# x in four transfers, two of them behind K's halves; later loads held until tile 1 of x is in; orders and PSUM banks changed

### What is the reference?

```python
x = L0_attn_x                                  # (2, 512, 256)
xn = _layernorm(x, axis=-1)
# attention: 16 query heads, 4 key/value heads of 128, RoPE, then linear attention with elu + 1
q, k, v = xn @ Wq.T, xn @ Wk.T, xn @ Wv.T      # rotated: q, k
qf, kf = jax.nn.elu(q) + 1.0, jax.nn.elu(k) + 1.0
state = state + k_s[..., :, None] * v_s[..., None, :]   # causal, over the 512 positions
z = z + k_s
num = jnp.einsum('bhe,bhed->bhd', q_s, state)
den = jnp.einsum('bhe,bhe->bh', q_s, z)[..., None] + EPS
attn = (num / den) @ Wo.T
# ffn: weights rounded to -1, 0, 1 times their mean absolute value
up, gate = xn @ ternary(W_up).T, xn @ ternary(W_gate).T
ffn = (jax.nn.silu(up) * gate) @ ternary(W_down).T
return x + attn + ffn
```

### What does the change do?

Tile 0 and tile 1 of x are loaded alone, then K's halves, then tiles 2 and 3 of x; each has its own semaphore, and the queue issues the rope table and all later loads only once tile 1 of x has landed. TensorE starts with 9 warm-up matmuls in place of 12, turns tiles 0 and 1, runs fillers of 256 columns, and takes K for tiles 0 and 1 first, then 2 and 3. Tiles 2 and 3 are centred by ScalarE with the sign turned (and turned back when the transposed tile is read). The rope scales, the splits of the weights, the order of the heads (0, 2, 1, 3), the two halves of the feed-forward part (1, 0) and the banks are ordered anew on all engines; nothing else is computed than before. `total` of the second and third feed-forward matrix also waits until the total before it has been read.

The tables of banks and releases and the later parts of TensorE's and VectorE's orders are left out.

```diff
--- before.py
+++ after.py
@@ -31,67 +31,67 @@
...
 PROJECTED = [
-    "k0", "k3", "k2", "k1", "v1", "v3", "v2", "q0", "v0", "q1", "q2", "q3",
+    "k0", "k1", "k2", "k3", "v0", "v2", "v1", "v3", "q0", "q2", "q1", "q3",
 ]
 ROTATED = [
-    "k0", "k3", "k2", "k1", "q0", "q1", "q2", "q3",
+    "k0", "k1", "k2", "k3", "q0", "q2", "q1", "q3",
 ]
...
 FEATURED = [
-    "k0", "k3", "k1", "k2", "q0", "q1", "q2", "q3",
+    "k0", "k1", "k2", "q0", "k3", "q2", "q1", "q3",
 ]
 TURNED = [
-    "k3", "q0", "q1", "q2", "q3",
+    "k3", "q0", "q2", "q1", "q3",
 ]
...
-X_LOW = [0, 2, 3, 1]
-SCALED_ROPE = [0, 3, 1, 2]
+X_LOW = [0, 1, 2, 3]
+SCALED_ROPE = [0, 1, 2, 3]
...
-ON_ACT = []
+ON_ACT = [2, 3]
...
-WARM_UPS = 12
+WARM_UPS = 9
...
@@ -160,7 +160,8 @@
         def ps_total(i):
             return bank[:, 7, DM + i:DM + i + 1]
 
-        first_x_loaded, rest_x_loaded, rope_loaded = sem("first_x_loaded"), sem("rest_x_loaded"), sem("rope_loaded")
+        x_loaded = [sem(f"x_loaded{t}") for t in range(TILES)]
+        rope_loaded = sem("rope_loaded")
         first_loaded = [sem(f"first_loaded{half}") for half in range(CT)]
         w_loaded = [sem(f"w_loaded{i}") for i in range(W_CHUNKS)]
         t_loaded = [sem(f"t_loaded{i}") for i in range(3)]
@@ -261,6 +262,9 @@
 
         @block.sync
         def _(sp):
+            def load_x(t):
+                sp.dma_start(x_in[:, t], x[:, t * DM:(t + 1) * DM]).then_inc(x_loaded[t], 16)
+
             def load_first(half):
                 sp.dma_start(first_half(half), w_attn[W_K][:, half * KV:(half + 1) * KV]).then_inc(first_loaded[half], 16)
 
@@ -270,10 +274,13 @@
             def load_t(i):
                 sp.dma_start(t_raw[:, i], w_ffn[i]).then_inc(t_loaded[i], 16)
 
-            sp.dma_start(x_in[:, 0], x[:, 0:DM]).then_inc(first_x_loaded, 16)
-            sp.dma_start(flat(x_in[:, 1:]), x[:, DM:]).then_inc(rest_x_loaded, 16)
+            load_x(0)
+            load_x(1)
             load_first(0)
             load_first(1)
+            load_x(2)
+            load_x(3)
+            sp.wait_ge(x_loaded[1], 16)
             sp.dma_start(rope_all[:, TILES * HD // 2:], rope).then_inc(rope_loaded, 16)
             load_w(W_V)
             for g in Q_ORDER:
@@ -341,6 +348,8 @@
                 pe.wait_ge(abs_done[i], 1)
                 if i == 0:
                     pe.wait_ge(means_set, 1)
+                else:
+                    pe.wait_ge(scaled, i)
                 nc.tensor.matmul(ps_total(i), means, abs_sum[:, i:i + 1], start=True, stop=True).then_inc(total_done, 1)
 
             def sum_state(i):
@@ -451,92 +460,95 @@
             pe.wait_ge(warm_set, 1)
             warm_up(WARM_UPS)
             turn_x(0)
-            turn_x(3)
-            turn_x(2)
+            turn_x(1)
+            fill(6)
             high("k0", halves=(0,))
+            high("k1", halves=(0,))
+            fill(2)
+            high("k1", halves=(1,))
+            low_input("k1")
             high("k0", halves=(1,))
             low_input("k0")
+            low_weights("k0", last=True)
+            turn_x(2)
+            low_weights("k1", last=True)
+            turn_x(3)
+            high("k2")
+            low_weights("k2")
+            low_input("k2", last=True)
             high("k3")
-            turn_x(1)
-            high("k2")
-            low_weights("k3")
-            low_weights("k0", last=True)
-            high("k1")
-            low_input("k3", last=True)
-            low_input("k2")
+            high("v2")
+            high("v0")
+            low_input("v0")
+            low_input("v2")
+            low_input("k3")
+            low_weights("k3", last=True)
+            low_weights("v0", last=True)
             high("v1")
+            low_weights("v2", last=True)
             low_input("v1")
-            low_weights("k2", last=True)
+            low_weights("v1", last=True)
+            high("q0")
             high("v3")
-            low_weights("k1")
-            low_input("k1", last=True)
-            low_weights("v1", last=True)
             low_input("v3")
             low_weights("v3", last=True)
-            turn("k3")
-            high("v2")
-            high("q0")
-            low_weights("q0")
-            low_weights("v2")
-            low_input("v2", last=True)
-            low_input("q0", last=True)
-            high("v0")
-            high("q1")
-            low_weights("q1")
-            low_weights("v0")
-            low_input("v0", last=True)
+            low_input("q0")
+            low_weights("q0", last=True)
             high("q2")
             low_input("q2")
+            low_weights("q2", last=True)
+            high("q1")
+            sum_state(0)
+            turn("k3")
+            low_input("q1")
+            low_weights("q1", last=True)
+            total(UP)
+            turn("q0")
             high("q3")
-            low_input("q1", last=True)
-            low_weights("q2", last=True)
-            turn("q0")
+            turn("q2")
             low_input("q3")
-            total(UP)
-            sum_state(0)
-            turn("q1")
             low_weights("q3", last=True)
             sum_state(1)
+            turn("q1")
+            from_state(0)
             score(0)
-            turn("q2")
             total(GATE)
...
@@ -546,7 +558,7 @@
             v.memset(means, 1.0 / DM).then_inc(means_set, 1)
 
             def statistics(t):
-                dve.wait_ge(rest_x_loaded if t else first_x_loaded, 16)
+                dve.wait_ge(x_loaded[t], 16)
                 v.bn_stats(stats[:, t], x_in[:, t]).then_inc(stats_done, 1)
                 dve.wait_ge(stats_done, through(STATISTICS, t))
                 v.bn_aggr(moments[:, t], stats[:, t]).then_inc(moments_done, 1)
@@ -636,63 +648,61 @@
                 dve.wait_ge(y_done, 3 * KVH + CHUNKS)
                 v.tensor_tensor(out_t, ps_y, x_in[:, OWN], ALU.add).then_inc(out_ready, 1)
 
+            statistics(1)
             statistics(0)
             centre(0)
+            centre(1)
+            input_lo(0)
+            input_lo(1)
+            statistics(2)
             statistics(3)
-            statistics(2)
-            centre(3)
-            centre(2)
-            input_lo(0)
-            statistics(1)
-            centre(1)
             input_lo(2)
             input_lo(3)
-            input_lo(1)
             rotate("k0")
             add_sine("k0")
-            rotate("k3")
-            add_sine("k3")
+            rotate("k1")
+            add_sine("k1")
+            feature("k0")
             rotate("k2")
             add_sine("k2")
-            feature("k0")
-            rotate("k1")
-            add_sine("k1")
-            feature_turned("k3")
-            rotate("q0")
-            add_sine("q0")
+            rotate("k3")
             feature("k1")
             feature("k2")
+            add_sine("k3")
+            rotate("q0")
+            rotate("q2")
+            add_sine("q0")
+            add_sine("q2")
             rotate("q1")
+            rescale(UP)
             add_sine("q1")
-            rescale(UP)
-            rotate("q2")
             feature_turned("q0")
-            add_sine("q2")
+            feature_turned("k3")
+            feature_turned("q2")
+            rotate("q3")
+            add_sine("q3")
+            mask_scores(0)
             feature_turned("q1")
-            rotate("q3")
-            mask_scores(0)
+            normalise(0)
             rescale(GATE)
-            add_sine("q3")
...
@@ -769,57 +779,59 @@
                 s.activation(hid_t[:, 0, 4 * c:4 * c + 4], heads(ps(f"H{c}")), ACT.Copy, scale=scale[:, DOWN:]
                              ).then_inc(hid_hi, 1)
 
+            split_first(0)
             input_hi(0)
-            split_first(0)
+            input_hi(1)
             split_first(1)
+            centre(2)
+            centre(3)
+            input_hi(2)
             input_hi(3)
-            input_hi(2)
-            input_hi(1)
             split_w(W_V)
             split_w(W_Q)
+            clip("k0")
+            exponential("k0")
             split_w(W_Q + 1)
-            clip("k0")
+            values(0)
+            values(2)
             split_w(W_Q + 2)
+            clip("k1")
+            clip("k2")
+            exponential("k1")
+            exponential("k2")
             values(1)
-            exponential("k0")
+            split_w(W_Q + 3)
             values(3)
-            split_w(W_Q + 3)
+            abs_sums(UP)
             clip("k3")
+            read_state(0)
             exponential("k3")
-            clip("k2")
-            values(2)
-            exponential("k2")
-            clip("k1")
-            exponential("k1")
-            values(0)
-            abs_sums(UP)
             clip("q0")
             exponential("q0")
+            clip("q2")
+            exponential("q2")
             abs_sums(GATE)
+            split_w(W_O)
             clip("q1")
             exponential("q1")
             read_state(1)
-            read_state(0)
```

(138 more changed lines are left out.)

### What did one profiled run look like?

How to read it: one execution, slowest core, us unless ns; L and a number is a source line. 1 busy time by engine, 2 the same in 40 slices (tenths; PEclk the granted TensorE clock), 3 DMA queues, 4 the chain that set the end, 5 groups by cost and what they waited for, 6 DMA issues and landing times.

```text
span 60.3 us, 951 instructions; the slowest of 8 cores (59.1 to 60.3 us)
## 1 busy us (share of the span) xinstructions
PE 54.7 (91%) x318; PEld 44.4 (74%) x318; DVE 39.7 (66%) x84; ACT 40.7 (67%) x56; POOL 35.0 (58%) x33
## 2 busy tenths in 40 slices
PE   0999568999999999999999999999999999999920
PEld 0333236778888888889996698896998889999910
DVE  3060697026999996999988991857956699940020
ACT  4500445086869999999999999199999999500000
POOL 5100079889999999940100099999939999100000
PEclk9999997569999999999999999999999999999999
DMA  0596699999898999998999100000000000000002
GB/s 0 124 196 236 109 240 330 310 274 348 296 342 331 353 342 326 315 225 320 339 339 350 54 0 0 0 0 0 0 16 0 0 0 0 0 0 0 0 0 87
DMA packets 2596, 9.36 MB, mean 155 GB/s; under 512 B 288, under 2 KB 544, under 8 KB 2208
## 3 DMA queue, kind: packets, MB, share of 16 engines
q1 hardware_dynamic: 2592, 9.31, 51.0%
HBM read 9.18 MB, written 0.13 MB: 154 GB/s over the span
## 4 chain that ended last, share of the span: by engine, by line
PE 80%; DMA 11%; SPq 2%; ACT 1%; DVE 1%; issue 1%
PE bank L311 30%; DMA w_raw<-w_attn 11%; PE bank L404 10%; PE bank L428 6%; PE bank L390 6%; PE bank L398 6%; PE bank L383 6%; PE bank L355 5%; PE bank L363 4%; PE bank L447 3%; PE bank L370 3%; PE bank L377 1%; ACT w_split L715 1%; PE bank L306 1%; DVE x_in L637 1%; SPq L274 1%
## 5 line engine op out<-in xcount | busy, mean ns | idle before, releaser
L842 POOL TENSOR_TENSOR w_split<-w_raw,w_split 128x1024 fp32r<-128x1024 f32 x9 | 21.4, 2403 | 0.0
L311 PE MATMUL bank<-w_split,xt 128*128 128x512 f32 x72 | 19.4, 422 | 0.5 <-ACT w_split L715 0.5
L311 PEld LDWEIGHTS bank<-w_split,xt 128*128 128x128 f32 x72 | 14.1, 202 | 3.5 <-ACT w_split L715 0.8
L721 ACT ACTIVATE w_split<-w_raw 128x1024 fp32r<-128x1024 f32 x9 | 9.4, 1055 | 1.4 <-DMA w_raw<-w_attn 1.4
L870 POOL TENSOR_SCALAR t_raw<-t_raw,inverse 128x2048 f32<-128x2048 f32 x3 | 5.9, 1977 | 6.6 <-DVE inverse L594 6.6
L759 ACT ACTIVATE tern<-t_raw,neg_round 128x2048 fp32r<-128x2048 f32 x3 | 6.0, 2000 | 1.3 <-POOL t_raw L870 1.3
L572 DVE TENSOR_TENSOR bank<-bank,rope_all 128x512 f32<-128x512 f32 x8 | 5.6, 696 | 1.8 <-PE bank L311 1.3
L294 PE MATMUL bank<-kt 128*128 128x512 bf16 x12 | 5.1, 617 | 1.5 <-DVE kt L544 1.5
L837 POOL TENSOR_TENSOR w_split<-w_raw,w_split 128x512 fp32r<-128x512 f32 x2 | 2.7, 1341 | 6.1 <-ACT w_split L715 6.1
L404 PE MATMUL bank<-w_split 128*128 128x256 f32 x48 | 6.2, 286 | 0.0
L710 ACT ACTIVATE xt<-bank 128x256 fp32r<-128x256 f32 x4 | 1.4, 377 | 6.7 <-PE bank L306 6.7
(11 more groups left out here) (66 smaller groups left out, 86.4 us busy)
## 6 DMA issues: line engine op xcount, KB each, us to landing
w_raw<-w_attn SPq DMA_DIRECT2D x9, 512.0 KB, 12.9
t_raw<-w_ffn SPq DMA_DIRECT2D x3, 1024.0 KB, 17.5
w_raw<-w_attn SPq DMA_DIRECT2D x2, 256.0 KB, 5.9
x_in<-x SPq DMA_DIRECT2D x1, 384.0 KB, 5.2
rope_all<-rope SPq DMA_DIRECT2D x1, 258.0 KB, 7.5
x_in<-x SPq DMA_DIRECT2D x1, 128.0 KB, 2.2
out<-x_in SPq DMA_DIRECT2D x1, 128.0 KB, 1.7
```

The source lines that it names most:

```text
L311: mm = nc.tensor.matmul(ps(name), xt[:, s, half, columns(tile_of(name))], weights(low, chunk_of(name), half), start=first, stop=last)
L721: s.activation(split(0, i), w_raw[:, i], ACT.Copy).then_inc(w_hi[i], 1)
L842: p.tensor_tensor(split(1, i), w_raw[:, i], raw(split(0, i)), ALU.subtract).then_inc(w_lo[i], 1)
```

### How long did it take before?

| | |
|---|---|
| median of 3 runs | 62.63 us (62.38 to 63.22) |
| profiled execution's own time | 62.33 us |
| its span, slowest of 8 cores | 60.3 us (59.1 to 60.3) |
| TensorE matmul | 54.7 us busy, 91% |
| TensorE weight load | 44.4 us, 74% |
| VectorE | 39.7 us, 66% |
| ScalarE | 40.7 us, 67% |
| GpSimd | 35.0 us, 58% |
| DMA | 9.36 MB, mean 155 GB/s |

### What was predicted before the run?

TensorE was taken to bound the kernel and, less visibly, the weights too. From 62.63 us, minus 0.9 (start), minus 0.4 (clock), plus 0.3 (new waits) gave 61.6; 0.5 back at the end gave 61.1 us, range 59.9 to 62.5.

### What happened to the run time?

Run time went up by 3.4%.

The changed kernel takes 64.31 us (median of 4 runs, 64.18 to 65.18) against 62.79 us for the kernel before: ratio 1.0341, 95% interval 1.0244 to 1.0437. It is slower; 61.1 us had been forecast. The profiled execution took 65.18 us, the highest of the four, so its spans are read core by core and not as the mean case.

A forecast was written before the change was run, and what follows sets the result against it.

The forecast's parts named there:

- TensorE's stream bounds the kernel: Whole kernel: TensorE's stream runs without a hole from K's second half at 9.32 us to the end.
- K's second half land at 6.4 us: Start: K waits for 768 KB only, so its second half lands at 6.4 us instead of 8.62.
- the stream start 2.2 us earlier: Start: ScalarE's split of K's second half ends near 7.1 us, so TensorE's stream starts about 2.2 us earlier.
- three fewer warm-ups would let tile 0 be turned at about 5.4 us: Start: with three fewer warm-ups TensorE turns tile 0 at about 5.4 us, in time for K's split.
- half of the clock loss would vanish: Clock, 9 to 15 us: fillers and the earlier start win back half of about 0.8 us, counted as 0.4.
- TensorE would wait 1.3 us for the low parts of V and Q: Weights: TensorE, now early, waits about 1.3 us for GpSimd's low parts, leaving a net gain of 0.9 us.
- V's low part, expected at 13.1 us: Weights: GpSimd starts V's low part after ScalarE's high part, at about 13.1 us instead of 13.9.
- The 0.3 us for new waits: After the weights: new waits at other banks' release or nearly full ScalarE cost 0.3 us.
- The gain sought from the loads: Start: K's earlier landing starts the stream about 2.2 us earlier; net gain 0.9 us after the weights' wait.
- The last 0.5 us: End: ScalarE's and GpSimd's work, spread anew, may return 0.5 us, taking 61.6 to 61.1 us.
- The case feared: Mid-kernel: new ScalarE and GpSimd orders leave TensorE waiting 2 us beyond the gain, 63.5 us; slower by over 2%: 0.08.

### Why was the prediction wrong?

The main cause of the loss is TensorE's clock after a start with fewer warm-ups. The change cuts the warm-ups from 12 to 9, and on five of the eight cores of the profiled execution TensorE then had nothing to do for 2.1 to 2.5 us before the first tile of x was turned. On four of them the record shows 1.2 GHz while K's products ran, for about 3 us on three cores and about 7 on the fourth; the fifth has no such record, but its products took as long. The changed kernel took 64.31 us against 62.79 before (ratio 1.0341); with 13 warm-ups and nothing else changed it took 62.54, level with the kernel before (ratio 1.0065, interval 0.9987 to 1.0144), and the cores with a reduced clock went from 10 of 32 to 5 of 78. The other way round, with 9 warm-ups in the kernel before, the cores that can be compared went from a median span of 59.1 to 60.2 us, and 12 of 24 showed a reduced clock instead of 7 of 44. Since the slowest of eight cores makes the time, it is enough that one core falls.

A second, smaller cause lies in the start itself. On the four slowest cores of the profiled execution the late tile 1 was centred while GpSimd made the low part of K, and two centrings took 1.62 us instead of 0.62. In a variant with 13 warm-ups and the old loads, cores at full clock with this collision had spans of 60.7 to 61.0 us and cores without it, with tile 1 as late, 59.9. The four slowest cores of the changed kernel took 62.2 to 63.3 us, so there about 1 us is the collision and about 2 us the clock; these sizes rest on single executions.

Point by point:

- That TensorE's stream bounds the kernel was right; it runs almost without holes from K's products to the end in both kernels.
- The forecast had K's second half land at 6.4 us instead of 8.62, since only 768 KB are in the queue up to its end, and the stream start 2.2 us earlier. This is the first step that failed. K's second half landed at 7.5 to 8.8 us (before at 8.1 to 8.8), because 1.0 to 1.4 MB had moved by then and less moved per microsecond from 3 to 6 us (56 to 140 GB/s, before 155 to 215). Why that rate fell is open. The start also had a new owner. VectorE now measures tile 1 before tile 0, so nothing starts before tile 1 lands, and that was at 5.7 to 6.3 us on five of eight cores. From there two statistics, two centrings, a turn and six fillers lead to a first product at 8.87 to 10.83 us on those cores, where all cores before had 8.2 to 8.8. On the three cores with an early tile 1 it was 7.6 to 9.1 us, since ScalarE there waits for K's first half before it takes the high part of x. The forecast counted bytes and did not follow the first product back through the new orders.
- That three fewer warm-ups would let tile 0 be turned at about 5.4 us is the step that failed most dearly. It was turned at 5.6 to 5.8 us on three cores and at 7.4 to 8.0 on the five late ones. In the kernel before the warm-ups ran until 5.8 to 6.8 us and tile 0, long centred, was turned right behind them.
- That half of the clock loss would vanish, a gain of 0.4 us, had the wrong sign. A low clock had hit 12 of 104 cores in the kernel before and hit 10 of 32 in the changed one. The fillers, counted on as help, do help: with them taken out it was 23 of 32 and 64.97 us. The Trainium skill, TensorE: Matmul & The Clock Gate, section "What's actually happening", puts it as "the default state is throttled, and activity releases the throttle"; these runs agree, the two changes in TensorE's activity alone having moved the count of low cores from 10 of 32 to 5 of 78 and to 23 of 32.
- That TensorE would wait 1.3 us for the low parts of V and Q did not happen. It was busy all of the time from 15 to 30 us on every core, and even the waits before (0.2 to 0.85 us in that stretch on seven cores) were gone. V's low part, expected at 13.1 us, began at 12.9 on one core and at 14.1 to 17.5 on the others, so it was presumably the new order of the products that hid it.
- The 0.3 us for new waits named the right kind of thing at too small a size: the third scale stands behind the normalising of head 1 in VectorE's order and leaves TensorE idle for 0.80 us on every core. With the two swapped the hole was 0.34 us and the kernel took 63.34 us, with an interval too wide to prove the gain by the times; from the first product to the end three cores at full clock took 50.6 to 50.7 us instead of 51.1.
- The gain sought from the loads is small, and of another kind than forecast: about 0.6 us per core at full clock (59.96 us with the old loads, 59.36 with the new, both with the new orders and 13 warm-ups). It comes with an earlier tile 1; K's second half landed no earlier by it (mean 7.9 against 8.0 us). The hole of 0.80 us is of the size to take this gain back, and would explain why the change with its warm-ups repaired is level with the kernel before and not faster; the two repairs were not run together.
- The last 0.5 us, expected back from the new spread of ScalarE's and GpSimd's work at the end, did not show: from the first product to the end a core at full clock took 51.1 us, and before it took 50.6 to 51.7. The case feared, a wait of 2 us in mid-kernel, did not come either, so the direction of the result was no confirmation of it.

A theory formed after the result failed too: that the dependence of the first product on tile 1 was the whole loss. With the old start put back (12 warm-ups, tile 0 first, no fillers) the kernel took 64.54 us where 61.4 had been expected, as the clock fell on 14 of 48 cores and, at full clock too, the stream behind the earlier start waited for K's second half. Why that start keeps its clock less often than the very similar one of the kernel before (12 of 104) is open; it turns two tiles less before K's products, but this was not tried by itself.

### What carries over to other kernels?

Warm-up matmuls are not a prefix of fixed size: here they had to reach towards the first real work of the slowest core, so look at when the input is first read on every core, not only on the profiled one, before taking any away. When loads are reordered, walk the chain of the first product back through the new orders of every engine; an order that reads the second tile first turns a transfer that was off the path into the path. Look also at what the later work then runs beside: here it met another engine's instruction and lost 1 us. And where eight cores are timed by their slowest, count how many cores fall to the low clock: the median core span rose by 0.9 us here (59.2 to 60.05), the mean of the slowest of eight by 1.5 (60.7 to 62.2).

### What did the runs show of the hardware?

- The landing of a 128 KB tile issued in the first 2 us varies by 2.4 us between cores of one execution (first read at 3.90 to 6.32 us for tile 1 of the changed kernel), though all cores issue it at the same time.
- Transfers issued later on the queue moved beside the earlier ones: when K's second half landed, with 768 KB in the queue up to its end, 1.0 to 1.4 MB had moved on each core.
- A core's low stretch at the start goes with a span about 2 us longer, or more: 61.3 us on average against 59.2 in the kernel before, 62.2 against 59.4 with 13 warm-ups.
- Two centrings on VectorE (fp32, 128x256) took 1.62 us instead of 0.62 where GpSimd's 1.27 us instruction began among them.
- Eight short fillers inside the start (1.7 us on the chain of core 0) are repaid through the clock: without them the cores at reduced clock went from 10 of 32 to 23 of 32 and the median core span from 60.05 to 61.3 us, although the cores with a late tile 1 were about 1 us better off.
- The record of the granted clock seems to miss some low stretches; the duration of a known matmul group (four transposes, 0.70 or 1.11 us, both recorded at full clock) shows it.
